# Rows transposed by TensorE instead of by DMA, empty tiles passed over without waits, five sum buffers instead of three

### Which function is being tuned?

```python
xn = layernorm(x)                       # 8 x 2048 x 1024
x = x + attention(xn) + ffn(xn)

def ffn(xf):                            # 1024 -> 512 -> 1024 per expert
    scores = sigmoid(xf @ gate_w.T + lb_bias)
    topw, topi = top_k(scores, 2)
    topw = topw / (topw.sum(-1) + 1e-08)
    for e in range(8):
        m = topi == e                   # the tokens of this expert
        wmean = (topw * m).sum() / maximum(m.sum(), 1)
        y = mlp(xf, expert_gate_w[e], expert_up_w[e], expert_down_w[e])
        out = out + where(m.any(-1), y * wmean, 0)
    return out + mlp(xf, shared_gate_w, shared_up_w, shared_down_w)
```

### Which lines change?

The layer norm's transposing DMA gives way to 16 transposes on TensorE a tile, into two PSUM banks (3 and 4), and two copies by ScalarE into xnT. The shared stage gets five xsb buffers, at another place, and two rings of five semaphores. In an expert tile without tokens TensorE no longer makes the waits that lie in the skipped part; ScalarE and VectorE still do.

```diff
+NX = 5
-    def unless(self, reg, val, q0, n0):
+    def unless(self, reg, val, q0, n0, seen=None):
...
-                    if i in waits:
+                    if i in waits and seen is None:
                         fn(e)
...
         self.q.append(f)
+        if seen is not None:
+            self.seen = seen
...
-    xtR = ring("xt", 3)
+    lnT_free = [None, None]
...
     def ln_b(t):
...
-        tk = xtR.fn(SP, lambda e: e.dma_start_transpose(
-            xnT.rearrange("p a b c -> p (a b) c")[:, :, t * 128:t * 128 + 128],
-            xrow[k].rearrange("p a b -> p (a b)")), hi, lo)
+        for hl in range(2):
+            for cci in range(8):
+                tk = trp(bank16(3 + hl)[:, cci, :], xrow[k][:, hl, cci * 128:cci * 128 + 128],
+                         hi, lo, t_id, lnT_free[hl], sig=cci == 7)
+            o = xnT[:, hl, :, t * 128:t * 128 + 128]
+            lnT_free[hl] = scp(o, bank16(3 + hl), tk)
         xrow_free[k] = (tk, dst)
-        xT_tok[t] = (tk,)
+        xT_tok[t] = tuple(lnT_free)
...
+    xsb = [A2.take(f"xsb{i}", [128, 512]) for i in range(NX)]
     A2 = Space(nc, "A2t", SB_HI - 8 * 1024 - 24, SB_HI)
-    xsb = [A2.take(f"xsb{i}", [128, 512]) for i in range(3)]
...
-    ub_free = [ev[95], ()]
+    ub_free = [ev[95], (lnT_free[0],)]
...
-    sxR = ring("sx", 3)
-    shR = ring("sh", 3)
+    sxR = ring("sx", NX)
+    shR = ring("sh", NX)
...
-        xs_tok[n] = sxR.go(SP, xsb[n % 3][:, :],
-                           xloc[t * 128:t * 128 + 128, co * 512:co * 512 + 512], sh_free[n % 3])
+        xs_tok[n] = sxR.go(SP, xsb[n % NX][:, :],
+                           xloc[t * 128:t * 128 + 128, co * 512:co * 512 + 512], sh_free[n % NX])
...
-                    db_free[:] = [None, rq[NQ - 2 + NQ % 2, "st"]]
+                    db_free[:] = [lnT_free[1], rq[NQ - 2 + NQ % 2, "st"]]
...
+        if i == 2:
+            for lane in (V, S):
+                lane.need(shR.all())
...
-    def pe_unless(j, q0, n0):
+    def pe_unless(j, q0, n0, seen):
...
-            PE.unless(lambda: r_pe[2 * (j % 3) + 1], 2, q0, n0)
+            PE.unless(lambda: r_pe[2 * (j % 3) + 1], 2, q0, n0, seen)
...
-        q0, n0 = len(PE.q), PE.n
+        q0, n0, seen = len(PE.q), PE.n, dict(PE.seen)
         PE.need([xg_tok[j], *gt_free])
...
-        q0, n0 = len(PE.q), PE.n
+        q0, n0, seen = len(PE.q), PE.n, dict(PE.seen)
         PE.need([mo[j, "ht"], *db2])
```

More of the change, by code:

```diff
@@ L949, in gu_step @@
         hT_tok[hf, ic, bl] = (hi, lo)
-    sxR = ring("sx", 3)
-    shR = ring("sh", 3)
+    sxR = ring("sx", NX)
+    shR = ring("sh", NX)
     xs_tok = {}
-    sh_free = [None] * 3
+    sh_free = [None] * NX
     db_free = []
@@ L975, in dn_step @@
         hT_free[:] = [tk]
-        x = xsb[n % 3]
+        x = xsb[n % NX]
         a = tt(V, x[:, :], x[:, :], b, AL.add, tk, xs_tok[n])
@@ L982, in sh_store @@
     def sh_store(n, t, co, a):
-        sh_free[n % 3] = shR.go(SP, SH[t * 128:t * 128 + 128, co * 512:co * 512 + 512],
-                                xsb[n % 3][:, :], a)
+        sh_free[n % NX] = shR.go(SP, SH[t * 128:t * 128 + 128, co * 512:co * 512 + 512],
+                                xsb[n % NX][:, :], a)
     M0 = lo2
@@ L1487, in m_gu @@
         gm[j] = tk
-        pe_unless(j, q0, n0)
+        pe_unless(j, q0, n0, seen)
     def m_post(j):
```

### Where does the old version spend its time?

One profiled execution on the slowest core, in us unless ns is written; L12 is line 12 of the kernel. 1 busy time (PEld: TensorE's weight loads), 2 busy tenths in 40 slices (PEclk: granted clock), 3 DMA queues, 4 the chain that ended last, 5 costly groups with the idle time before them and its releaser, 6 DMA issues.

```text
span 2728.6 us, 49945 instructions; the slowest of 8 cores (2684.1 to 2728.6 us)
## 1 busy us (share of the span) xinstructions
PE 2482.7 (91%) x18220; PEld 1356.2 (50%) x18220; DVE 1330.1 (49%) x2141; ACT 953.7 (35%) x1435; POOL 386.0 (14%) x256
## 2 busy tenths in 40 slices
PE   5699997998899999969999899999899999998799
PEld 2345543544344444427777677777544444443344
DVE  7522775766742122228888788778412321111233
ACT  2223544544221021117777677767311111112000
POOL 0000000000000000000000100000364455550111
PEclk9899998999999999979999999999999999999899
DMA  8955999995344430446884787341477787655675
GB/s 224 232 141 131 165 170 153 180 159 128 123 148 142 142 109 27 135 143 123 131 137 119 115 128 133 67 59 40 112 191 156 193 178 184 177 146 123 179 248 202
DMA packets 432514, 395.37 MB, mean 145 GB/s; under 512 B 267632, under 2 KB 361456, under 8 KB 432240
## 3 DMA queue, kind: packets, MB, share of 16 engines
q1 hardware_dynamic: 403536, 284.65, 48.4%
q0 software_dynamic: 28704, 106.97, 15.9%
HBM read 240.29 MB, written 116.39 MB: 131 GB/s over the span
## 4 chain that ended last, share of the span: by engine, by line
PE 59%; DVE 14%; DMA 10%; issue 7%; ACT 7%; SPq 2%; DVEq 0%; ACTq 0%; POOL 0%; PEldq 0%; POOLq 0%
PE psum L213 40%; PE psum L1480 13%; PE psum L1525 7%; DVE pl L221 3%; ACT p L241 3%; DMA SH<-xsb 2%; DVE t1b L221 2%; DMA stag<-qrow 2%; DVE oo L221 1%; DMA wpl<-wprj 1%; SPq L421 1%; SPq L117 1%; ACT xqs L241 1%; DVE ss L244 1%; DVE ph L232 1%
## 5 line engine op out<-in xcount | busy, mean ns | idle before, releaser
L213 PE MATMUL psum<-wb,xnT 128*128 128x512 bf16 x2304 | 528.4, 389 | 53.3 <-DMA xnT<-xrow 33.8
L213 PE MATMUL psum<-vt,ph 128*128 128x129 bf16 (+1 forms) x4352 | 410.2, 221 | 57.8 <-DVE pl L221 35.3
L213 PEld LDWEIGHTS psum<-vt,ph 128*128 128x128 bf16 x4352 | 345.7, 99 | 125.3 <-issue 93.7
L213 PE MATMUL psum<-vt,pl 128*128 128x129 bf16 x2176 | 393.6, 223 | 1.4 <-issue 1.4
L1480 PE MATMUL psum<-gub,xgT 128*128 128x512 bf16 x1728 | 381.3, 381 | 6.4 <-DVE mh L221 3.2
L213 PEld LDWEIGHTS psum<-wb,xnT 128*128 128x128 bf16 x2304 | 223.8, 99 | 324.1 <-issue 80.6
L221 DVE TENSOR_TENSOR pl<-p,ph 128x1024 bf16<-128x1024 f32 (+1 forms) x288 | 336.0, 1167 | 54.1 <-DVE ph L232 27.7
L213 PE MATMUL psum<-xnT,guw 128*128 128x512 bf16 x1536 | 336.7, 383 | 3.8 <-DVE hh L221 3.8
L241 ACT ACTIVATE p<-psum 128x1024 f32<-128x1024 f32 (+1 forms) x288 | 280.1, 973 | 101.5 <-PE psum L213 88.5
L1480 PEld LDWEIGHTS psum<-gub,xgT 128*128 128x128 bf16 x1728 | 169.3, 98 | 212.6 <-issue 11.4
L213 PEld LDWEIGHTS psum<-xnT,guw 128*128 128x128 bf16 x1536 | 151.4, 99 | 188.3 <-issue 10.0
(11 more groups left out here) (182 smaller groups left out, 2339.7 us busy)
## 6 DMA issues: line engine op xcount, KB each, us to landing
wx<-wexp POOLq DMA_DIRECT2D x42, 1024.0 KB, 7.3
xqb<-xrem POOLq DMA_DIRECT2D x56, 512.0 KB, 7.4
XG<-zer SPq DMA_DIRECT2D x39, 512.0 KB, 5.5
YD<-yb SPq DMA_DIRECT2D x39, 512.0 KB, 3.5
wld<-wsgu SPq DMA_DIRECT2D x32, 512.0 KB, 5.1
wld<-wqkv SPq DMA_DIRECT2D x24, 512.0 KB, 7.2
xr<-xloc SPq DMA_DIRECT2D x16, 512.0 KB, 5.8
XN<-xrow SPq DMA_DIRECT2D x16, 512.0 KB, 5.7
```

The source lines that it names most:

```text
L213: return PE.do(lambda e: e.matmul(o, lhsT, rhs, start=start, stop=stop, skip_group_check=skip), *toks, sig=sig)
```

### How long did it take before?

| | us |
|---|---|
| median of 3 runs | 2728.09 |
| lowest, highest | 2724.3, 2730.82 |
| profiled execution, its own time | 2730.18 |
| its span on the slowest core (core 1) | 2728.6 |
| spans of the other cores | 2684.1 to 2727.6 |

### What was predicted before the run?

TensorE, busy for 91% of the span, was taken as the bound, so only its idle stretches could shrink: 2728 - 9 (transposes) - 14 (buffers) - 16 (empty tiles) = 2689 us, between 2668 and 2710 us.

### Did it help?

The kernel now needs 1.2% less time.

The kernel now takes 2699.71 us (median of 4 runs, 2690.54 to 2708.8), against 2729.45 us before: a ratio of 0.988, 95% interval 0.9845 to 0.9914.

The account below looks back on a forecast made before the run.

Parts of the forecast that it names:

- 9 us from the transposes: First stage: removing 33.7 us of DMA transpose waits, less 15 us of transposes and about 10 us of new waits, nets 9 us.
- 14 us from the buffers: Shared stage: of TensorE's 20.3 us of waits for sums, 14 us should go; late landings among the head's loads may still show.
- 16 us from the empty tiles: Behind the last product with tokens: of TensorE's 19.07 us wait, 16 us saved, as perhaps 3 us come back later.
- 33.7 us of waits for transfers: First stage: TensorE's 57.6 us of waits for DMA transposes without the first, 23.9 us, mostly the fill; 33.7 us removable.
- 15 us of transposes: TensorE: 16 transposes of 128 columns a tile at 57 ns each, 0.9 us a tile, 15 us in all.
- new waits: First stage: TensorE waits where VectorE also centres and splits a weight piece; three such places and the second tile, about 10 us.
- the projection starts at once: After the last product with tokens: without the empty tiles' waits, 19.07 us on TensorE, the output projection begins immediately.
- The way to slower: First stage: copies and subtractions loop through three engines, tiles last about 11 us instead of 7, 60 us more, about 2749 us.
- what is saved in these stretches reaches the end: TensorE's three idle stretches: none overlaps another and TensorE's order behind each is fixed, so savings should shorten the whole kernel.

### Why was the prediction right in sum and wrong in its parts?

Forecast were 2689 us from 2728, as 9 us from the transposes, 14 us from the buffers and 16 us from the empty tiles. Measured: 2699.7 us, ratio 0.988 (0.9845 to 0.9914), inside the stated range. The main cause is the five buffers: with them alone the kernel took 0.9897 of the time before (0.9855 to 0.994), and the stretch of the shared down products fell from 364.4 to 338.3 us. That the forecast of 39 us lies near the 30 us measured is partly luck: by the stages the buffers gave 27 us, the empty tiles 7 and the transposes nothing, so 13 us too little was forecast for the first and 9 us too much for each of the others.

**Buffers: right mechanism, size too small.** With three buffers TensorE waited 20.3 us in this stage for sums that waited for a load, and the load for a store's landing. The prediction kept 6 us of this because loads land late among the loads of the first attention head. None were left with the whole change, and at most 1.51 us on a core with the buffers alone. On the slowest core a load landed in up to 6.1 us before and 17.1 us after, and a store in up to 15.0 us before, so loads do land late; but with five buffers they start early enough. The second miss was the clock: behind the longer waits the products ran at a lower granted clock, 13.00 us instead of 10.52 for 48 of them, with 0.79 of full speed granted in the mean. Waits of 20.3 us cost 27 us. A long wait on TensorE is to be priced with the slow products that follow it.

**Transposes: a gain of 9 us was forecast, nothing came.** The forecast took 33.7 us of waits for transfers away and put 15 us of transposes and 10 us of new waits in their place. With the DMA transposes put back into the changed kernel, the first stage (the layer norm and the first QKV group, up to the last gate product) ended at 166.1 and 162.6 us in the mean over the cores; with the transposes on TensorE at 164.2 and 166.2 us. The terms were named, but the new waits were put too low. The timeline of all engines after, at a tile where VectorE also splits a weight piece:

```profile
86.17 1.22 DVE L248 TENSOR_REDUCE wmn<-wld 128x8 f32<-128x1024 f32 x1
86.76 0.75 PE L217 MATMUL psum<-gst,xnT 128*128 128x8 bf16 x24
...
87.77 1.23 DVE L225 TENSOR_TENSOR wld<-wld,wmn 128x1024 f32<-128x1024 f32 x1
89.08 1.04 ACT L242 CAST wb<-wld 128x1024 bf16<-128x1024 f32 x1 [3.88 <-DVE wld L225]
90.30 1.23 DVE L225 TENSOR_TENSOR wb<-wld,wb 128x1024 bf16<-128x1024 f32 x1 [1.30 <-ACT wb L242]
91.44 1.22 DVE L225 TENSOR_TENSOR xrow<-xr,xrow 128x1024 bf16<-128x1024 f32 x1
...
92.91 1.86 PE L221 MATMUL psum<-idb,xrow 128*128 128x128 bf16 x16 [5.40 <-DVE xrow L225]
```

TensorE had its next products ready, but the transposes of a later tile stood ahead of them in its list, and these needed the subtraction that VectorE did only after centring and splitting a weight piece. Four such waits make 16.4 us (34.0 us for the subtraction, less the 17.6 us before the first tile). The 16 transposes of a tile took 1.05 us where nothing held them up, 0.9 us of it before the next product began, and 1.86 us behind a wait; the 24 products behind it took 6.33 us instead of 5.34. In the mean over the cores TensorE was idle for 43.1 us of the stage instead of 58.5, and busy for 121.1 us instead of 105.3: what the waits gave back, the time of the transposes took. The forecast had 24 us less idle time and 15 us more busy time. The step that failed is the new waits, forecast at 10 us: behind the first tile the subtraction cost 16.2 us in the mean over the cores and ScalarE's copies another 2.0 us. The clock does not make the difference: 0.88 of full speed was granted in this stage before and 0.89 after. That the order matters was shown by emptying a tile's sums before copying the transposed rows: the stage fell to 154.9 us, 10 us less. The DMA engines' busy share in this stage fell from about 1.0 to 0.58, and that bought no time.

**Empty tiles: 16 us were forecast, 7 came.** The step that failed is that the projection starts at once when the waits are gone. In the kernel before, TensorE waited 19.07 us between its last product with tokens and the projection, and the chain of waits shows the three transfers that were waited for:

```profile
2532.72 3.64 DMA hTm<-hro
...
2537.81 5.01 DMA hTm<-hro
...
2544.18 3.73 DMA hTm<-hro
```

The chain of waits after, for the same place (PEldq is TensorE's own sequencer, L77 the branch that asks whether a tile is without tokens):

```profile
2510.86 1.83 PEldq L77
...
2513.56 3.54 PEldq L77
```

Behind the transfers lay TensorE's own time for stepping over each tile: register loads of 0.3 us, increments, and branches, of which three took 1.83, 3.54 and, the last, 2.88 us, where the six others of the same line took 0.07 to 0.31 us. A wait of 13.31 us was left. With the skipped products left out of the code of the last two tiles, all nine branches took 0.07 to 0.18 us, and the wait was 5.63 us. In the kernel before, the same three branches took 0.32, 2.72 and 0.40 us, with the waits for transfers between them. So two things ran side by side, and taking away one showed the other. The Trainium skill, "Runtime: NRT & Kernel Launch", section "Instruction fetch mechanics", says that a taken branch whose target lies outside the two loaded pages makes the engine fetch the target page by DMA before it goes on. That agrees with branches that turn short once there is less code to step over; the fetch itself was not isolated here, and the page has no duration for it.

**The way to slower** (a loop through three engines of 11 us for every tile) came about in part: behind the first tiles a tile took 6.7 us, and 13 to 14 us where a weight piece was split, which happened at three tiles.

**What reached the end, and what stays open.** The prediction held that what is saved in these stretches reaches the end. By the mean over the cores, in executions on one chip, it did: the kernel before took 2716.2 us, with the buffers alone 2692.7 us, with the buffers and the passing over 2685.3 us (2 executions), and with the transposes as well 2686.6 us (3 executions). These means scatter by 1 to 7 us (standard deviation) from one execution to the next, so the 7 us of the passing over are less firm than the buffers' 23.5 us. The stages of before and after differ by 27 + 7 us where something was gained, these means by 29.6 us. The remaining few us lie within the scatter of the QKV groups, the attention and the experts (5 to 8 us between cores), and nothing here attributes them.

### What carries over to other kernels?

When a load has to wait for a store in an in-order queue, everything behind it waits too: count the buffers so that a load waits only for a store that is long done, and price a long wait on TensorE with the slower products behind it (here 1.6 to 2.7 us more behind waits of 3.3 to 8.4 us). When work moves from a transfer to engines that run in order, look at which instruction stands in front of it on each engine, since a busy engine now waits where a queue waited before. And before taking away a wait, ask what else runs in its shadow.

### What did the runs show of the hardware?

Stepping over code that is not executed is not free: TensorE's branches of one line took 0.07 to 0.31 us in some places and 1.83, 2.88 and 3.54 us in others, and with the skipped products left out of the code none took more than 0.18 us; TensorE's wait there fell from 13.31 us to 5.63 us. In the changed kernel, after a wait of 5.40 us, 16 transposes took 1.86 us instead of 1.05 and 24 products 6.33 us instead of 5.34; the granted clock from 92 to 102 us was 0.77 of full speed in the mean, and 1.00 from 102 to 109 us.
